# Modulation made inside the first attention stage, transfers in order of need, and a kept modulated input

## What was changed

The stage `modulation` is gone. `attention_l0` now has an opening of its own in each engine's program. It makes the sections scale1 and shift1 first, gamma1 somewhat later, and the other five in the last pass of the body, from weights loaded over the place of Wqkv when its last use is over. A section's product is made in four strips of 32 output partitions, one for each 128 rows of the contraction, and a second matmul with the constant `fold` adds the strips up and turns them to features. The transfers are issued on one queue in the order in which they are used, and a projection waits for its own part of Wqkv. The rope table is made during the first batch. The modulation vectors stay in SBUF for all stages. In `mlp_l1`, the first pass over a block writes its modulated input to DRAM, and the second pass loads that instead of x3.

```diff
-        CONSTS = 16 * 6
-        flat_prob = prob[:, :, :, :].rearrange("p a t l -> p (a t l)")
-        weights = SplitWeights(sem, [(io["WqkvT"], wqkv[0], wqkv[1]), (io["WprojT"], wproj[0], wproj[1])],
-                               [flat_prob[:, i * 1024:(i + 1) * 1024] for i in range(4)] + [y[:, :, :].rearrange("p t c -> p (t c)"),
-                                square[:, :]])
...
+        CONSTS = 16 * 5
+        order = [("qkv", i, i + 2) for i in range(0, 3 * CC, 2)] + [("proj", 0, 2), ("proj", 2, 4)]
+        weights = ChunkWeights(sem, "w", tiles, {"qkv": io["WqkvT"], "proj": io["WprojT"]}, order)
+        SECTIONS = [SCALE1, SHIFT1, GAMMA1, SCALE2, SHIFT2, GAMMA2, "tw1", "tw2"]
+        NM, EARLY = len(SECTIONS), 3
+        PRODUCT_BANK, FOLD_BANK = [0, 1, None, 0, 1, 0, 2, 3], [2, 3, None, 2, 3, 1, 0, 1]
...
+        homes = [nc.alloc_sbuf_tensor_at(f"a0_section{i}", [P, CC, C], F32, offset=at) for i, at in
+                 enumerate([prob_base, prob_base + 4 * CC * C, pT_base] + [wqkv_base + 4 * CC * C * i for i in range(5)])]
...
+                def load_section(i):
+                    n = SECTIONS[i]
+                    src = io[f"{n}T"] if isinstance(n, str) else io["WadaT"][:, :, n * C:(n + 1) * C]
+                    sp.dma_start(homes[i][:, :, :], src).then_inc(section_loaded[i], 16)
...
+                def store_gamma(i, n):
+                    sp.wait_ge(feat_ready, i + 1)
+                    sp.dma_start(scratch["gamma"][:, n * C:(n + 1) * C], gam[:, :]).then_inc(gam_stored, 16)
...
+                load_section(0)
+                load_front(At(0, 0))
+                load_section(1)
+                weights.load(sp, 0)
+                weights.load(sp, 1)
+                for dst, src in [(qbias[:, :], io["q_bias"].partition_broadcast(P)),
+                                 (sm[:, 0:H0], io["scale_mul_log"].partition_broadcast(P)),
+                                 (vbias[:, :], io["v_bias"].partition_broadcast(P)),
+                                 (pbias[:, :], io["bproj"].partition_broadcast(P)),
+                                 (mask[:, :, :], io["mask"])]:
+                    sp.dma_start(dst, src).then_inc(consts_loaded, 16)
+                weights.load(sp, 2)
+                weights.load(sp, 3)
+                load_front(At(0, 1))
+                weights.load(sp, 4)
+                weights.load(sp, 5)
+                load_section(2)
+                load_bada(GAMMA1)
...
-                    if (b + 2).live():
+                    if (b + 2).live() and (b + 2).value() > 1:
...
+                    if b.first():
+                        store_gamma(2, GAMMA1)
+                        sp.wait_ge(gam_stored, 16)
+                        load_bada(GAMMA2)
+                    if b.value() == B - 1:
+                        sp.wait_ge(v_ready, B * TB)
+                        for i in range(EARLY, NM):
+                            load_section(i)
...
+                def opening():
+                    first, second = At(0, 0), At(0, 1)
+                    for pair in range(2):
+                        modulate(first, pair)
+                        weights.round(act, pair)
+                    weights.round(act, 2)
+                    weights.round(act, 3)
+                    act.wait_ge(const_ready, 2)
+                    act.activation(sm[:, 0:H0], sm[:, 0:H0], ACT.Exp).then_inc(const_ready, 1)
+                    take_k(first, 0)
+                    squares(first, 0)
+                    weights.round(act, 4)
+                    take_k(first, 1)
+                    squares(first, 1)
+                    weights.round(act, 5)
+                    modulate(second, 0)
+                    modulate(second, 1)
+                    weights.round(act, 6)
+                    take_heads(first, 0)
+                    weights.round(act, 7)
...
+                def section_product(i):
+                    x = cond if isinstance(SECTIONS[i], str) else silu
+                    pe.wait_ge(section_loaded[i], 16)
+                    if i == EARLY:
+                        pe.wait_ge(max_ready, B * H0)
...
+                    ps = section_bank(PRODUCT_BANK[i])
+                    for k in range(CC):
+                        last = pe.matmul(ps[32 * k:32 * (k + 1), :], x[:, k, :], homes[i][:, k, :], start=True, stop=True)
+                    last.then_inc(product_ready, 1)
+                def section_fold(i):
+                    pe.wait_ge(row_ready, i + 1)
+                    if i == 7:
+                        pe.wait_ge(feat_ready, 6)
+                    ps = section_bank(FOLD_BANK[i])
+                    if SECTIONS[i] in (GAMMA1, GAMMA2):
+                        pe.matmul(ps[0:B, :], fold[:, :], rows[:, i % 2, :], start=True, stop=True).then_inc(fold_ready, 1)
+                    else:
+                        for c in range(CC):
+                            last = pe.matmul(ps[:, c * B:(c + 1) * B], rows[:, i % 2, c * P:(c + 1) * P], fold[:, :], start=True, stop=True)
+                        last.then_inc(fold_ready, 1)
                 def transposes_h(b, pair):
...
+                        pe.wait_ge(hl_ready, b.count(2, 2))
                     wait_bank(pe, use, b)
                     for k in range(CC):
+                        if b.first() and k % 2 == 0:
+                            pe.wait_ge(hl_ready, k // 2 + 1)
+                            weights.wait_for(pe, "qkv", section * CC + k)
...
+                    if b.value() == B:
+                        section_product(3)
+                        section_product(4)
...
+                    if b.value() == B:
+                        section_fold(3)
+                        section_product(5)
...
+                        section_product(6)
                     if now:
                         transposes_p(b, 10)
                     if back:
                         project_out(b - 1, 1)
+                    if b.value() == B:
+                        section_fold(6)
+                        section_product(7)
+                        section_fold(7)
                     if now:
...
+                def opening():
+                    first, second = At(0, 0), At(0, 1)
+                    section_product(0)
+                    section_product(1)
+                    transposes_h(first, 0)
+                    transposes_h(first, 1)
+                    section_fold(0)
+                    section_fold(1)
+                    project_q(first, 0)
+                    project_k(first, 0)
+                    project_q(first, 1)
+                    project_k(first, 1)
+                    project_v(first, 0)
+                    project_v(first, 1)
+                    transposes_h(second, 0)
+                    transposes_h(second, 1)
+                    transposes_qk(first, 0)
+                    transposes_qk(first, 1)
+                    scores(first, 0)
+                    section_product(2)
+                    project_q(second, 0)
+                    section_fold(2)
+                    scores(first, 1)
...
+                        shift, layer = int(n in (SHIFT1, SHIFT2)), int(n in (SCALE2, SHIFT2))
+                        ins = dve.scalar_tensor_tensor(out=mods["mod0"][layer][:, :, shift, :], in0=src, scalar=1.0 - shift,
+                                                       in1=bada_feat[:, n - SCALE1, :].unsqueeze(1).to_broadcast([P, B, CC]),
...
+                def chain(ins):
+                    nonlocal done
...
+                    chain(dve.tensor_tensor(ang[:, :, :], posf[:, :].unsqueeze(2).to_broadcast([P, NT, HALF]),
...
+                def opening():
+                    first, second = At(0, 0), At(0, 1)
+                    angles()
+                    dve.wait_ge(early_loaded, 80)
+                    take_rows(0)
+                    for t in range(TB):
+                        layer_norm(first, t)
+                        normalise(first, t)
+                    take_rows(1)
+                    by_feature(0)
+                    by_feature(1)
+                    for pair in range(2):
+                        low_h(first, pair)
+                        weights.rest(dve, pair)
+                    weights.rest(dve, 2)
+                    weights.rest(dve, 3)
+                    limit_scales()
+                    take_q(first, 0)
+                    square_sums(first, 0)
+                    take_q(first, 1)
+                    weights.rest(dve, 4)
+                    layer_norm(second, 0)
+                    layer_norm(second, 1)
+                    square_sums(first, 1)
+                    weights.rest(dve, 5)
+                    normalise(second, 0)
+                    normalise(second, 1)
+                    take_v(first, 0)
+                    dve.wait_ge(const_ready, 3)
+                    inverses(first, 0)
+                    make_unit(first, 0)
+                    take_v(first, 1)
+                    low_h(second, 0)
```

(174 more changed lines are left out.)

306 lines of the change are left out of this document (116 added, 190 removed).

## The program it belongs to

```python
ada = (silu(cond) @ Wada.T + bada).reshape(Bs, 1, 6, C)
gamma1, gamma2, scale1, scale2, shift1, shift2 = [ada[:, :, i, :] for i in range(6)]
x = x + attn(_ln(x) * (scale1 + 1.0) + shift1) * gamma1          # 16 heads of 32, q and k normalised
h = gelu_tanh((_ln(x) * (scale2 + 1.0) + shift2) @ Wfc1.T + bfc1)
x = x + (h @ Wfc2.T + bfc2) * gamma2

def ada_rms(x, t, w, tw):
    n = x * rsqrt(mean(square(x), axis=-1, keepdims=True) + EPS)
    return n * (w * (1.0 + t @ tw.T))[:, None, :]
h = ada_rms(x, cond, ln1_w, ln1_tw)                                # 8 query heads of 64, one kv head, rope
x = x + attention(h) @ Wo.T
h = ada_rms(x, cond, ln2_w, ln2_tw)
x = x + (silu(h @ Wg.T) * (h @ Wu.T)) @ Wd.T
```

## Baseline

| what | value |
|---|---|
| median of three runs | 3181.33 us |
| the profiled execution's own time | 3179.65 us |
| its span | 3177.9 us |
| TensorE matmul, busy | 2996.2 us (94% of the span) |
| VectorE / ScalarE / GpSimd, busy | 1386.3 / 1337.7 / 891.1 us |
| DMA, mean over the span | 56 GB/s |
| the first two of 40 slices, TensorE busy in tenths | 4 and 8; nearly all others 9 |

### Its profile

One profiled execution on the slowest core, in us unless ns is written; L12 is line 12 of the kernel. 1 busy time (PEld: TensorE's weight loads), 2 busy tenths in 40 slices (PEclk: granted clock), 3 DMA queues, 4 the chain that ended last, 5 costly groups with the idle time before them and its releaser, 6 DMA issues. The chain is left out here.

```text
span 3177.9 us, 46009 instructions
## 1 busy us (share of the span) xinstructions
PE 2996.2 (94%) x16120; PEld 2357.7 (74%) x16120; DVE 1386.3 (44%) x3776; ACT 1337.7 (42%) x3335; POOL 891.1 (28%) x752
## 2 busy tenths in 40 slices
PE   4899999996999999999699999699999999999999
PEld 1677777774777777877577777488887888888787
DVE  3577777774422222222266666343233343323332
ACT  2577777774433233223266666432222232222221
POOL 0588888885011100111155555200000000000000
PEclk7899999998999999999799999899999999999999
DMA  6001111112211101111211111402111131211101
GB/s 213 18 25 48 48 48 48 48 41 77 114 47 47 38 14 43 47 47 34 72 40 60 63 64 56 153 15 67 40 47 47 40 113 47 67 40 47 47 27 40
DMA packets 101588, 177.62 MB, mean 56 GB/s; under 512 B 18768, under 2 KB 21712, under 8 KB 100960
## 3 DMA queue, kind: packets, MB, share of 16 engines
q1 hardware_dynamic: 90128, 147.15, 14.0%
q10 hardware_dynamic: 11232, 27.53, 2.4%
HBM read 131.39 MB, written 43.25 MB: 55 GB/s over the span
## 5 line engine op out<-in xcount | busy, mean ns | idle before, releaser
L97 PE MATMUL m_psU<-m_hh,m_up_high 128*128 128x512 f32 x1024 | 408.5, 399 | 4.7 <-DVE m_hl L1346 4.7
L98 PE MATMUL m_psU<-m_hl,m_up_high 128*128 128x512 f32 x1024 | 405.6, 396 | 0.0
L99 PE MATMUL m_psD<-m_down_high,m_ul 128*128 128x512 f32 x1024 | 405.0, 396 | 0.0
L99 PE MATMUL m_psU<-m_hh,m_up_low 128*128 128x512 f32 x1024 | 404.9, 395 | 0.0
L98 PE MATMUL m_psD<-m_down_low,m_uh 128*128 128x512 f32 x1024 | 404.9, 395 | 0.0
L97 PE MATMUL m_psD<-m_down_high,m_uh 128*128 128x512 f32 x1024 | 404.6, 395 | 0.0
L2284 DVE TENSOR_TENSOR m_u<-m_psU,m_gate 128x512 f32<-128x512 f32 x128 | 88.5, 691 | 563.0 <-PE m_psU L99 562.9
L2139 POOL TENSOR_TENSOR m_rstd<-m_var,m_minus_half 128x4 f32<-128x4 f32 x16 | 17.3, 1080 | 1000.6 <-DVE m_var L2267 1000.6
L1239 ACT ACTIVATE m_act<-m_psU,m_b 128x512 f32<-128x512 f32 x128 | 87.9, 687 | 469.3 <-PE m_psU L99 469.3
L1350 DVE TENSOR_TENSOR m_ul<-m_act,m_uh 128x512 fp32r<-128x512 f32 x128 | 103.1, 806 | 376.9 <-ACT m_uh L1242 376.8
L616 ACT ACTIVATE a_prob<-a_prob,a_nmax 128x256 f32<-128x256 f32 x512 | 253.3, 499 | 24.6 <-DVE a_nmax L941 24.6
(11 more groups left out here) (193 smaller groups left out, 6241.6 us busy)
## 6 DMA issues: line engine op xcount, KB each, us to landing
m_xin<-x SPq DMA_DIRECT2D x96, 256.0 KB, 3.0
a_xin<-x SPq DMA_DIRECT2D x32, 512.0 KB, 4.8
a_xres<-x SPq DMA_DIRECT2D x64, 256.0 KB, 3.8
x<-a_y SPq DMA_DIRECT2D x64, 256.0 KB, 2.0
m_xres<-x SPq DMA_DIRECT2D x64, 256.0 KB, 4.0
x<-m_y SPq DMA_DIRECT2D x64, 256.0 KB, 2.0
x3h<-m_y SPq DMA_DIRECT2D x32, 256.0 KB, 2.2
m_xres<-x3h SPq DMA_DIRECT2D x32, 256.0 KB, 3.6
```

Of the source, the lines that this page charges most:

```text
L97: eng.matmul(out, stat[0], mov[0], start=first, stop=False)
L98: eng.matmul(out, stat[0], mov[1], start=False, stop=False)
L99: return eng.matmul(out, stat[1], mov[0], start=False, stop=last)
```

## Timing with the edit

Faster: a run takes 1.7% less time than it did.

| what | before | after |
|---|---|---|
| median time, four runs each | 3181.81 us | 3127.36 us (3125.0 to 3130.64) |
| ratio of after to before, 95% interval | | 0.9831 (0.9815 to 0.9846) |
| the profiled execution's own time | 3179.65 us | 3125.0 us |
| its span | 3177.9 us | 3122.8 us |
| TensorE matmul, busy | 2996.2 us | 2970.6 us |

The kernel became faster by 54.5 us, or 1.7%. Both traces are compared at the same landmarks of TensorE's program. The last two columns are the time from the landmark above.

A forecast was written before the change was run, and what follows sets the result against it. The prediction took TensorE, busy 94% of the span, to bound the kernel. Its terms, -58 (opening), +3 (first batch), +5 (drain) and -14 (last stage), summed to -64 us, so 3117 us, range 3103 to 3132.

The forecast's parts named there:

- The direction: Whole kernel: it becomes faster, chance 0.96, against 0.01 for the same and 0.03 for slower.
- the two large terms: First projection at about 22 us instead of 80.35 (-58 us), and 128 transposes dropped in the last stage (-14 us).
- a sum of -64 us: Whole kernel: -58 opening, +3 first batch, +5 drain, -14 last stage, giving 3117 us.
- the second pass's transposes: Last stage: the second pass drops 128 transposes, saving about 14 us, as TensorE is the limit there.
- The step that mis-sized the opening: Opening: 3.5 MB there by about 17 us, then some 5 us of steps; first projection at about 22 us.
- The chain behind the first projection: First attention, to the transposes of q and k: keeps its 28 us, Wqkv's later parts arriving at that pace.
- The step that failed in size and in engine: First batch: the angles, about 8 us of VectorE, now fall beside other work and cost +3 us.
- The drain: First attention's drain: five added sections, each about 0.6 us product, about 1 us with fold; with waits some +5 us.
- The feared transfers: Slower case: section loads ahead of the residual's, a starved first batch and kept-input transfers together give back 75 us, 3192 us.

## Review

### Why the prediction held within its range, and which of its terms missed

**The main cause.** The kernel became faster by 54.5 us because the first projection of the first attention starts at 27.25 us instead of 80.35 us, and because the last stage no longer makes 128 transposes a second time. The two profiled executions give -53.1 us and -15.7 us for these, and 13.8 us are given back elsewhere (9.0 us of it in the first batch), which leaves 55 us. With the old modulation stage put back ahead of the new opening the first projection started at 64.22 us: the new opening alone brings 16.1 us, and making only two sections ahead of the first projection, inside the attention, brings the other 37.0, of which 13.3 are given back where the other sections, the angles and the sines now stand. With the modulated input computed again in the second pass, the kernel took 3139.98 us, 12.6 us more, and the last stage 17.0 us more.

**The direction, the two large terms and the range held.** 3117 us was forecast with a range of 3103 to 3132, from a sum of -64 us, and 3127.36 us was measured, so the sum was 10 us too large. That the gain lies in the opening, and that the second pass's transposes come off the path in full, was right. Their saving, forecast at 14 us for 128 from a row of eight in 1.03 us, measured 15.7 us. That the total stayed within the range is in part luck: the opening missed by 5 us and the first batch by 6 us to one side, and the drain and the last stage made up 4.5 us of that on the other.

**The step that mis-sized the opening.** It said that once 3.5 MB are there, near 17 us, rounding, fold, modulation and low halves take some 5 us more, which gives 22 us. The transfers kept to it: in the kernel that rounds Wqkv first, ScalarE could begin the second of the two pieces at 16.70 us. The steps took 10 us. The second section was usable at 14.29 us; behind it stood 8 transposes (1.97 us) and two folds (3.44 us) on TensorE, then the modulation, then the rounding of the first piece of Wqkv (1.04 us) and its rest (1.23 us), one behind the other. With rounding and rest put ahead of the modulation the first projection started at 25.59 us, so their order was worth 1.7 us. TensorE's half pace is worth about 2.5 us by an estimate from the lengths: the same transposes took 1.03 us and a fold 0.96 us later in the same execution. This step missed by 5.3 us.

**The chain behind the first projection.** It was forecast to keep its 28 us. It took 29.29 us in the profiled execution and 27.26 us in that of the kernel that computes the modulated input again, whose program is the same up to here. The length held. That the parts of Wqkv come at the chain's pace held only in part, since TensorE waited 2.18 us at 44.87 us for VectorE to take the rest of one.

**The step that failed in size and in engine: +3 us for the first batch, for the rope table's angles on VectorE.** The stretch from the first transposes of q and k to those of the next batch grew by 9.0 us. VectorE's angle steps, left out alone, gave back 0.7 us. ScalarE's two sines, which the sum did not name, gave back 3.7 us when left out alone: they need another table than the exponentials on either side, so that 1.28 us of table load, 2.03 us of sines and another 1.28 us of table load stand ahead of the exponentials, which every later head waits for. By the Trainium skill (ScalarE: Activation LUTs, What ACT_TABLE_LOAD costs), a switch of tables takes 1.28 us for the load and about 2.66 us with the engine's drain. The trace agrees with the load's length, and the next activation starts 0.01 us behind its end. From the end of the last sine (86.59 us) to the first exponential pass 1.31 us, so no drain beyond the load shows here, and the measurement decides. A part of VectorE's steps lay hidden behind the sines: both together started the exponentials 4.8 us later than in the kernel with the old stage kept, where leaving out the sines alone brought 3.1 us. The sum also put nothing down for the third section (gamma1), which is made in the first batch. Its product took 1.8 us of TensorE and its fold 1.0 us, and up to TensorE's next wait (71.05 us) the batch took 14.5 us against 12.5 us in the kernel with the old stage kept, 2.0 us more. With 1.0 us ahead of the second transposes of q and k, which goes away with the angle steps, this makes 7.8 of the 8.8 us between these two kernels; the rest stays open.

**The drain.** For the other five sections, made in the last pass of the first attention, +5 us was forecast. Against before, the stretch with the drain grew by 2.2 us, and against the kernel with the modulation stage kept, whose drain has no sections, by 4.5 us. The size came out, but not by its working. A section was foreseen at 0.6 us for the product and 1 us with its fold, and took 1.07 us and 1.0 us, twice as much. TensorE ended its part of this stretch 9.3 us later than in the kernel with the stage kept, and its wait for the next stage's constants was 4.8 us shorter (17.6 against 22.4 us), so about half of the sections' cost hides behind the store of the last tile. The Trainium skill (TensorEngine Tiling (Array Packing), Theoretical Speedup) gives up to 4 times for strips of 32. The trace agrees as far as 3.4 times: 1.07 us for a section in four strips against 3.61 us in one.

**The feared transfers.** Section loads ahead of the residual's, and the kept input's 16 MB, held up nothing that shows: from 684 us, before the section loads are issued, to the end of the drain TensorE waits for no transfer. The two stages behind it took 0.9 and 0.3 us more than before, and the last stage gained all of its transposes.

### What to carry to other kernels

When a preparatory stage is moved into the first stage that uses it, count for each engine what now stands in front of the chain that feeds the matmuls; here 4.6 us of sines and table loads on ScalarE cost 3.7 us, and 6.3 us of steps on VectorE cost 0.7 us as long as the sines hid the rest. An opening is set by the longest chain of small dependent steps: work that hangs only on a transfer (rounding weights) belongs ahead of work that hangs on a result. Find the cause of a wait by leaving out its suspect, since the engine that the profile names may itself be waiting for another.

### What the hardware showed that was not expected

The granted clock of TensorE in the opening differs from run to run with the same program up to that point. By stretch, in after and then in the kernel that modulates again:

```profile
40.00:54.00 14.00, 8.84 (x34) 6.42 (x32) 8.97 (x20) 5.23 (x9) 11.17 (x5) 0.88 0.01 2
54.00:64.00 10.00, 7.46 (x40) 4.44 (x41) 4.43 (x10) 3.72 (x6) 2.40 (x2) 0.66 0.00 0
```

```profile
40.00:54.00 14.00, 6.88 (x32) 5.29 (x32) 10.03 (x19) 6.27 (x10) 12.71 (x6) 1.00 0.01 2
54.00:64.00 10.00, 9.93 (x63) 6.25 (x64) 5.95 (x27) 5.79 (x18) 0.35 (x1) 0.83 0.00 0
```

In both, TensorE had waited 2.2 us for a piece of Wqkv near 43 us and then went on; in the first the mean granted clock of 40 to 54 us is 0.88 of the full 2.4 GHz, so a part of it ran at 1.2 GHz (the matmuls from 45 to 48 us start 0.43 us apart, and later ones 0.23 us), and in the second it is 1.00. The landmark of q and k then stands at 56.54 us and at 54.08 us, and the next one 48.49 and 46.78 us behind it. Two more kernels have the same program up to the first of these, and they fall in with the two: from the first projection to this landmark it took 29.17 us without the sines at a clock of 0.88 and 27.06 us without the angle steps at 1.00, beside 29.29 and 27.26 us. Some 4 us of an opening with gaps are thus a matter of the run, and a difference of that size should be taken only between traces with the same clock.
